# Graph network sort: two weight parts turned among the prefix products, two counts swapped, eight columns moved from VectorE to ScalarE

### What does this kernel compute?

```python
def reference(x, src, dst, edge_weight, W0, b0, W1, alpha):   # x 1250 x 512, 41250 edges, float32
    h = relu(layernorm(x))
    m = relu(concat([h[src], h[dst]], axis=1) @ W0.T + b0)      # W0 512 x 1024
    x = x + segment_sum(m, src, 1250)
    h = relu(layernorm(x))
    g = einsum("ni,oi->no", h, W1)                              # W1 512 x 512
    out = segment_sum(g[src] * edge_weight[:, None], dst, 1250)
    return x + where(out >= 0, out, alpha * out)
```

### What was edited?

In each of chunks 0 to 3, two columns of kind V become kind A, eight in all. The two whole turns of parts 2 and 3 of the weights no longer stand ahead of the first prefix product of chunk 0; `weights_part` now covers parts 2 to 7 in 18 steps, of which 14 stand behind the prefix products 1 to 14 and four behind the last. The counts of chunks 3 and 4 come after these, use each other's banks of PSUM, and only the last one waits for the split of the weights.

```diff
-KINDS = ["AADADADADAVDADAADADADAADADADVADAD" * 2] * (NCHUNK - 1) + ["DAADVADADAV" * 2 + "DAADVADAVAV" * 2 + "DAADVADAAAV" * 2]
+KINDS = ["AADADADADAVDADAADADADAADADADAADAD" + "AADADADADAADADAADADADAADADADVADAD"] * (NCHUNK - 1) + ["DAADVADADAV" * 2 + "DAADVADAVAV" * 2 + "DAADVADAAAV" * 2]
@@
-            COUNT_BANKS = ((4, 5), (0, 2), (0, 2), (6, 7), (4, 5))
+            COUNT_BANKS = ((4, 5), (0, 2), (0, 2), (4, 5), (6, 7))
@@
                     def weights_part(n):
 
-                        if n < 2:
-                            low_w(2 + n)
-                            return
-                        pair, part = divmod(n - 2, 6)
-                        i = 2 * (pair + 2) + part // 2 % 2
+                        pair, part = divmod(n, 6)
+                        i = 2 * (pair + 1) + part // 2 % 2
                         if part < 4:
                             turn_w(i, range(part % 2 * 2, part % 2 * 2 + 2))
                         else:
-                            low_w(2 * (pair + 2) + part - 4)
+                            low_w(2 * (pair + 1) + part - 4)
@@
                     low_w(0)
                     low_w(1)
-                    turn_w(2, range(KC))
-                    turn_w(3, range(KC))
                     pe.wait_ge(slot_bases, 1)
                     pe.matmul(base_col_ps, tile_base[0:1, :], ones[0:1, 0:1], start=True, stop=True).then_inc(base_col, 1)
                     for g in range(NPICK):
                         prefix(0, g)
-                        if g < 14:
-                            weights_part(g)
-
+                        if g > 0:
+                            weights_part(g - 1)
+                    for n in range(NPICK - 1, 18):
+                        weights_part(n)
+                    pe.wait_ge(picked, NPICK)
+                    count(3)
                     pe.wait_ge(w_lo, 2 * KC)
-                    count(3)
-                    pe.wait_ge(picked, NPICK)
                     count(4)
```

### What did one profiled run look like?

The page is one execution under the profiler, slowest core; times in us unless marked ns, Lnnn a source line. Parts: engine busy times, 40 slices in busy tenths (PEclk is TensorE's granted clock), DMA queues, the critical chain, the costliest instruction groups (busy, mean ns, idle before and its releaser), DMA issues.

```text
span 998.0 us, 20340 instructions
## 1 busy us (share of the span) xinstructions
PE 960.6 (96%) x4761; PEld 781.1 (78%) x4762; DVE 876.9 (88%) x1778; ACT 763.5 (77%) x1627; POOL 653.1 (65%) x942
## 2 busy tenths in 40 slices
PE   5899999999899999999999999999999999999997
PEld 5678887887688888888887888888888788777876
DVE  7799999997599999999999999999999788864444
ACT  3579898898588888888888888888888777664110
POOL 4688888888667777777777777777777665530000
PEclk9889999999999999999999999999999999999999
DMA  4300000000111111111111111111111011010011
GB/s 145 85 4 4 3 3 3 2 2 2 56 43 43 43 42 41 42 42 43 41 41 41 41 41 42 43 42 42 41 44 35 31 32 31 21 44 1 21 42 42
DMA packets 35732, 35.16 MB, mean 35 GB/s; under 512 B 7650, under 2 KB 31967, under 8 KB 35684
## 3 DMA queue, kind: packets, MB, share of 16 engines
q1 hardware_dynamic: 30394, 31.45, 10.3%
q0 software_dynamic: 4368, 0.68, 1.7%
q10 hardware_dynamic: 922, 2.44, 0.7%
HBM read 30.92 MB, written 3.28 MB: 34 GB/s over the span
## 4 chain that ended last, share of the span: by engine, by line
PE 69%; DVE 2%; ACT 1%; DMA 1%; issue 0%; POOL 0%; POOLq 0%; ACTq 0%
PE node_ps L1220 8%; PE edge_ps L1259 8%; PE edge_ps L1264 8%; PE node_ps L1221 8%; PE edge_ps L1260 8%; PE edge_ps L1265 8%; PE m_ps L1231 4%; PE psum L1372 3%; PE psum L1374 3%; PE psum L1373 3%; PE m_ps L1354 1%; PE edge_ps L1332 1%; PE edge_ps L1333 1%; PE edge_ps L1324 1%; PE edge_ps L1328 1%; PE edge_ps L1329 1%
## 5 line engine op out<-in xcount | busy, mean ns | idle before, releaser
L1461 ACT ACTIVATE msg_hi<-edge_ps 128x512 fp32r<-128x512 f32 x332 | 197.9, 596 | 57.7 <-PE edge_ps L1265 57.7
L1176 POOL TENSOR_TENSOR M<-M,pair_w 125x125 f32 x332 | 161.1, 485 | 123.8 <-DVE pair_w L1608 94.0
L1622 DVE SCALAR_TENSOR_TENSOR msg_lo<-edge_ps,msg_hi 128x512 fp32r<-128x512 f32 x332 | 223.6, 683 | 15.2 <-ACT msg_hi L1461 10.7
L444 POOL DMA_INDIRECT edge_table<-fields,row_no x132 | 167.5, 1269 | 46.8 <-issue 46.5
L911 ACT ACTIVATE lane_piece<-hot_lane,fields 125x128 fp32r<-125x128 bf16 x504 | 156.8, 393 | 10.5 <-DVE hot_lane L547 10.0
L755 PE MATMUL psum<-hot_tile,lane_piece 125*128 125x384 f32 x594 | 147.5, 370 | 7.2 <-ACT lane_piece L911 5.4
L1160 POOL TENSOR_TENSOR hot_w<-hot_d,weight_l 128x252 fp32r<-128x252 bf16 x166 | 141.4, 852 | 0.0
L1220 PE MATMUL node_ps<-msg_hi,hot_s 128*125 128x512 f32 x332 | 134.6, 405 | 0.2 <-DVE msg_lo L1622 0.2
L1259 PE MATMUL edge_ps<-b_hi,turned_d 125*128 x332 | 131.9, 397 | 1.2 <-ACT turned_s L1445 0.9
L1264 PE MATMUL edge_ps<-a_hi,turned_s 125*128 x332 | 131.2, 395 | 0.6 <-ACT turned_s L1445 0.6
L1260 PE MATMUL edge_ps<-b_lo,turned_d 125*128 x332 | 130.8, 394 | 0.0
(11 more groups left out here) (264 smaller groups left out, 2055.3 us busy)
## 6 DMA issues: line engine op xcount, KB each, us to landing
spread<-edge_rows SPq DMA_DIRECT2D x190, 125.0 KB
out_dram<-result SPq DMA_DIRECT2D x10, 224.0 KB
edge_table<-fields,row_no POOLq DMA_INDIRECT x132, 2.6
w_in<-in_L_gnn_W_dram ACTq DMA_DIRECT2D x1, 2048.0 KB, 12.1
S<-in_x_dram SPq DMA_DIRECT2D x1, 1792.0 KB
w_in<-in_L_gnn_W_dram SPq DMA_DIRECT2D x1, 1024.0 KB, 5.6
S<-in_x_dram SPq DMA_DIRECT2D x1, 448.0 KB
edge_table<-zeros POOLq DMA_DIRECT2D x1, 384.0 KB, 9.0
```

What stands on the lines that cost most here:

```text
L444: pool.indirect_dma_start(table_dram[:, :], bass.IndirectOffsetOnAxis(ap=row_no[:, c:c + 1], axis=0), fields[:, c, 0:TABLE_FIELDS], None). ...
L1176: pool.tensor_tensor(part, part, pair_w[h][:, j, 0, 0:BN], ALU.add).then_inc(m_added, 1)
L1461: act.activation(msg_hi[j][:], edge_ps[j][:], ACT.Relu).then_inc(hi_ready, 1)
L1622: dve.scalar_tensor_tensor(out=msg_lo[j][:], in0=edge_ps[j][:], scalar=0.0, in1=msg_hi[j][:].bitcast(F32), op0=ALU.max, op1=ALU.subtract). ...
```

### How fast was the old version?

| | |
|---|---|
| time, median of 3 runs | 999.8 us (998.38 to 1002.12) |
| profiled execution | 999.74 us, its span 998.0 us |
| busy over the span | TensorE 96%, VectorE 88%, ScalarE 77%, GpSimd 65% |
| first column on VectorE / first lane piece on ScalarE / first placement on TensorE | 43.77 / 44.45 / 45.58 us |
| `hot_lane`, what VectorE makes in an A column in place of the V column's pieces | 290 ns |

### Faster or slower?

New time over old: 0.9965, so close to no change.

The changed kernel takes 995.62 us, median of 20 runs (991.79 to 999.08), the kernel before 998.75 us in as many (995.95 to 1002.12). The ratio is 0.9965, 95% interval 0.9955 to 0.9976, so it is about 3.5 us faster, which is inside 0.5%. The profiled execution after took 996.06 us with a span of 994.3 us.

A forecast was written before the change was run, and what follows sets the result against it. The prediction took GpSimd's scatter chain, ending in the scattered table VectorE waits for, to bound the sort. An earlier start gains 3.6 us, less 0.2 for imperfect following: 999.8 - 3.4 = 996.4 us, range 993.8 to 999.6.

The forecast's parts named there:

- the start of GpSimd's scatters: Start of the sort: with picks and slots ending 3.6 us earlier, GpSimd's scatters were to start 3.6 us sooner.
- the length of their chain: GpSimd in the sort: 129 scatters of about 1.57 us each were to keep their chain's length and only start sooner.
- Step 1: Ahead of VectorE's first pick: without two whole weight parts on TensorE, chunk 0's prefix products start about 3.9 us earlier.
- Step 2: VectorE's picks and slots in chunk 0: turned parts fill gaps, a pick takes 0.64 us, the end comes 3.6 us earlier.
- Step 3: After the last prefix: the two counts of 3.65 us end 2.0 us earlier, ScalarE's pieces begin 2.4 us earlier.
- Step 4: GpSimd's scatters, about 1.57 us each, keep their chain's length and only start sooner, gaining 3.6 us.
- Step 5: ScalarE in chunks 0 to 3: the eight columns' 9.4 us fit into some 21 us of idle time.
- The rival at 1005.4 us: ScalarE, busy 36.8 to 39.2 of 42 us a chunk, becomes the pace, its 9.4 us on the path; slower 0.07.

### Why was the prediction right, and which terms of it were off?

I forecast 996.4 us, 3.4 us less than the 999.8 us of three runs; 995.62 us were measured, and by the ratio of 0.9965 about 3.5 us less (3.1 between the medians, as 20 runs gave 998.75 us before). The direction and the path were right. But two terms of the sum were off by over a microsecond each, the start of GpSimd's scatters (3.6 us sooner forecast, 2.32 in the profiles) and the length of their chain (unchanged forecast, 1.75 us shorter), and they cancelled. That the gain came out within 0.1 us of the forecast by the ratio is luck.

**The main cause.** The sort, the part of the kernel ahead of the edge loop, ends when GpSimd's 132 scatters have landed and VectorE reads the table back, and the change acts on that chain at both ends: it starts it sooner and makes it shorter. In the profiles the first scatter moved from 44.66 to 42.34 us (2.32 us), and the stretch from there to the read went from 211.99 to 210.24 us (1.75 us); together the 4.07 us by which VectorE reads sooner (256.65 to 252.58 us). In both profiles TensorE's placements, the other work that has to be done by then, ended 1.6 and 1.5 us ahead of the read (255.06 and 251.09 us). That the chain ends the sort of the changed kernel is shown by holding GpSimd alone until the first placement: its first scatter came 2.61 us later, at 44.95 us, and the read 2.41 us later, at 254.99 us, though TensorE's last placement had ended 6.2 us ahead. The kernel took 999.59 us, 4.0 more than the changed one; of the 3.6 us between the two profiled executions 2.4 lie at the read and the rest is behind the sort. With the new order of TensorE alone, and the old columns, it took 997.76 us, and its chain started sooner at the old length; with the eight columns alone 996.97 us, and its chain was as short as with both. Over the executions the stretch from first scatter to read follows the kinds of columns and not where it starts:

| kernel | first scatter | read | between | mean scatter, ns |
|---|---|---|---|---|
| before | 44.66 | 256.65 | 211.99 | 1269 |
| new order, old columns | 41.61 | 253.66 | 212.05 | 1270 |
| old order, new columns | 43.07 | 253.24 | 210.17 | 1254 |
| whole change | 42.34 | 252.58 | 210.24 | 1257 |
| whole change, GpSimd held | 44.95 | 254.99 | 210.04 | 1254 |
| whole change, 30 products more on TensorE ahead of the histogram | 41.76 | 252.05 | 210.29 | 1257 |

With the columns alone TensorE's last placement ended at 253.04 us, together with the chain, so the read of that row is partly TensorE's.

**Step 1, the block of two whole turns of weight parts goes from ahead of the first pick: right.** 3.9 us forecast, 4.02 us measured (first pick at 30.09, then 26.07 us).

**Step 2, the picks keep their pace of 0.64 us and the slots come 3.6 us sooner: wrong in the profiled pair, 2.3 us.** The forecast had the turned parts fill the gaps between the prefix products. I took the pace from rows of which most lie behind 31 us, where four products take 0.61 us. The picks moved into the stretch before it, where a half part, the four turning products between two prefixes, takes 1.06 us, and a step of prefix and half part took 1.24 us. VectorE waited 0.40, 0.56 and 0.56 us, and from the first pick to the reduction behind the last it took 10.87 us, where it was 9.17. The sign was in the profile before: there 16 of these products took 3.78 us at 25.28 us, four in 0.95, against 0.61 from 32 us on. The granted clock is shown as 1.00 there and hid it; with the new order alone the records do show 0.50 (1.2 GHz) next to four products of 1.06 us, and 1.00 (2.4 GHz) next to 0.61. How much the slow stretch costs differs from execution to execution: VectorE's first column, right behind the slots, stood at 43.77 and 42.18 us in two profiles of the old order, and at 41.46, 40.72 and 39.59 us in three of the new one (whole change, order alone, GpSimd held). In the last, half parts took 0.61 us from 26.98 us on and the forecast pace held. The Trainium skill, page "TensorE: Matmul & The Clock Gate", section "HAM oscillation — how this bites in real kernels", warns that gaps in TensorE's work can set its clock back to the lower level; the trace of the kernel with GpSimd held agrees, where TensorE stood idle for 4.08 us until 254.94 us and the clock was 0.50 from 256 to 259 us.

**Step 3, the counts 2.0 and the lane pieces 2.4 us sooner: wrong, 0.5 and 1.2 us.** The counts began at 38.89 in place of 39.43 us and ended as much sooner, ScalarE's first lane piece began at 43.23 in place of 44.45. Most of it is the same slow stretch: the last prefix product moved by 2.42 us only (38.59 to 36.17 us). The rest is the third weight pair behind it: from there to the counts it takes 2.72 us, where it was 0.84, 1.9 us more against the 1.6 that the forecast allows. It cost nothing at the end, as the placements don't end the sort; they followed by 3.97 us (255.06 to 251.09 us).

**Step 4, the chain of scatters keeps its length: wrong, 1.75 us shorter.** I had counted the eight columns as a relief for VectorE's and TensorE's chain alone. They shorten GpSimd's scatters: the mean fell with the columns, in either order of TensorE, and didn't with the order alone. Where it comes from can be read off single scatters (whole change, timeline):

```profile
243.48 1.26 POOL L444 DMA_INDIRECT edge_table<-fields,row_no  x1 [0.30 <-issue]
...
244.85 0.60 DVE L551 SCALAR_TENSOR_TENSOR lane_piece<-iota,lane,fields 125x384 fp32r<-125x384 f32 x1
245.04 1.58 POOL L444 DMA_INDIRECT edge_table<-fields,row_no  x1 [0.30 <-issue]
```

The scatter at 245.04 starts while VectorE makes the three pieces of a V column and takes 1.58 us; the one at 243.48, in whose time VectorE makes other things, takes 1.26. Counted over the trace, 29 scatters overlapped such an instruction before (mean 1344 ns) and 21 after (1344 ns). The eight that went all lay in the stretches where VectorE also picks: before, 8 of the 48 scatters there overlapped both a pick and a three-piece product, 1344 ns in the mean, and the other 40 took 1211 ns; after, all 48 overlapped a pick alone, at 1199 ns. The eight are 8 x 0.145 = 1.16 us and the other 40 are 40 x 0.012 = 0.5 us, together the 1.6 us by which all 132 got shorter. Away from the picks nothing changed: 21 scatters beside a three-piece product and 63 others, 1344 and 1271 ns before, 1344 and 1272 ns after. The Trainium skill, page "SBUF — State Buffer", section "Who interferes with whom", says that a VectorE instruction with two inputs from SBUF contends with a GpSimd instruction that reads SBUF; the three-piece product has two such inputs, and the traces agree in direction. So do other products of VectorE with two such inputs, those that make the one-hot planes: 24 scatters that overlapped one of them, and neither a pick nor a three-piece product, took 1352 ns, the 39 that overlapped none of the three 1222 ns (before). That a lock is what happens here is not shown by these runs.

**Step 5, ScalarE takes the 9.4 us without becoming the pace: right.** The idle time set against it was 19.2 us by the rows before, and not some 21, as two of the four stretches are 41 us long. Its idle time ahead of the pieces fell from 10.5 to 4.4 us, and its busiest stretch of 42 us (81 to 123 us) has 40.38 us of work. The rival at 1005.4 us, in which ScalarE becomes the pace, needed those 9.4 us on the path of the placements, which don't end the sort.

**What stays open.** The parts alone measured 0.9987 (0.9971 to 1.0003) for the order and 0.9985 (0.9971 to 1.0000) for the columns; their product of 0.9972 is within the noise of the whole 0.9965. Behind the read, in code that is the same, the five profiles without a held GpSimd differ by 1.7 us (740.0 to 741.7 us), about as much as each part is worth. Executions with the same code up to there also differ by up to 2 us in when the picks end (reduction at 36.94, 36.20 and 34.97 us), so the split 2.3 to 1.75 us is that of the traces, not of the times. 30 products more on TensorE ahead of the histogram shortened the histogram's own 30 products from 3.02 to 1.76 us, but the half parts still took 1.06 us at a clock of 0.50; the kernel took 993.89 us in five runs, which isn't clear of the whole change's time. The stretch of TensorE's placements, first to last, is 209.5 us before, 209.0 with the order alone, 209.1 with the columns alone and 206.7 with both (206.3 with GpSimd held besides, 206.7 with the 30 products). Why it is shorter with both isn't settled. The clock is a candidate that wasn't tried: its mean from 40 to 66 us was 0.67 before, 0.80 with either part alone, 0.93 with both, and 0.87 in the other two with both. With the columns alone the last placement and the scatters came out together (253.04 and 253.24 us), so in that execution a shorter chain would have brought nothing without the new order. The scatters' lengths don't go by that clock: 1270 and 1254 ns at the same 0.80.

### What carries over to other kernels?

Look for the chain whose engine waits for nothing between its items, here 132 scatters 0.30 us apart: its end moved with its start (3.05 us sooner, read 2.99 us sooner, with the new order alone) and with the length of an item, until with the columns alone another chain came out together with it. The length of an item here depended on what the neighbour engine ran at that time. When work is moved to an earlier stretch, price it by rows of that stretch and not of the one it came from, and compare one instruction's length in both even where the clock column reads 1.00.

### What did the runs show of the hardware?

- TensorE's granted clock stood at 0.50 for some microseconds during or right behind the counts of chunks 3 and 4 in every profile (before: 41 to 54 us, the counts from 39.43 to 43.08; whole change: 44 to 47 us, the counts from 38.89 to 42.54). Before, it fell while the counts ran and TensorE was busy without a gap (0.87 from 40 to 41 us, 0.50 from 41 us). Whether the small products brought it down wasn't tried.
- When it rises ahead of the picks isn't fixed by the program: half parts took 1.06 us until 29 us or more in the profile of the whole change, until 28 us with the new order alone, and only the first one (25.82 us) with GpSimd held, whose reduction stood at 34.97 us against 36.94 us with the same code ahead of it.
- One and the same scatter instruction of GpSimd takes 1.17 to 1.88 us in these traces, and longer, in the mean, where it overlaps a product of VectorE with two inputs from SBUF: away from the picks 1328 ns beside a three-piece product alone, 1352 beside a product that makes one-hot planes alone, 1222 beside neither, before, and within 1 ns of that after.
